# Queries and keys projected transposed, stacks in four transfers, routing in three parts: an attention and experts layer

### What is the reference?

```python
xn = _layernorm(x)
q, k, v = heads(xn @ Wqkv.T)                       # 16 heads, head size 8
q = q * cos + _rotate_half(q) * sin                # the same for k
scores = einsum('bhqd,bhkd->bhqk', q, k) / sqrt(8) # kept where j <= i and |i - j| <= 64
attn = softmax(scores) @ v
ffn = sum over e of w_e * (gelu(xn @ w1[e] + b1[e]) @ w2[e] + b2[e])   # w_e: softmax of the top 2 gates
return x + attn @ Wproj.T + bproj + ffn
```

### What does the change do?

The projection makes the weights stationary and the tokens moving, so that its result has the 128 channels on the partitions and 256 tokens on the free axis, one half for the even and one for the odd members of each rotated pair; the transposes and their tile go. Weights are put in that order once on GpSimd. The tables of cosines and sines are transposed likewise. ScalarE writes the high part twice; the stack's axes are swapped and six transfers become four; loads stand ahead of those of the values in the queue. Routing works in three parts, of 16, 24 and 24 tiles, and scatters begin after the first; from unit 0 on they wait for transposed scores. Steps of preparation begin 20 instead of 22 units ahead; the expert stage and the values use other PSUM banks.

```diff
-FIRST = -22
-SOON = 12
-ROUTE = 18
-SPREAD = (1.0, 1.7, 2.6, 2.1)
+FIRST = -20
+RT = (0, 16, 40, NT)
+NRT = len(RT) - 1
+def routed(k):
+    return FIRST + 4 * ((BT.index(RT[k + 1]) - 2) // 2)
+ROUTE = routed(NRT - 1)
+SPREAD = (2.0, 1.05, 1.05, 1.05)
...
-    middle = ((("add", 20), ("out", -4), ("mput", 4), ("residual", -8)), (("hi", 19),),
-              (("norm_y", -6), ("rest", 18), ("mget", 2), ("expand", 2)), (("rope", 21), ("mid", 17)))
-    late = ((("turn_qk", 20), ("lo", 16), ("write", 16)), (("turn_o", -5), ("msplit", 7), ("write", 15)),
-            (("qk", 22), ("turn_y", -6)), (("lo", 17), ("vload", 5), ("load", 13), ("proj", -7), ("turn_m", 5)))
+    middle = ((("rest", 16), ("out", -4), ("mput", 4), ("residual", -8), ("mid", 16)), (("rope", 19),),
+              (("norm_y", -6), ("mget", 2), ("expand", 2)), (("add", 17), ("hi", 17)))
+    late = ((("qk", 20), ("lo", 16)), (("turn_o", -5), ("msplit", 7), ("write", 15)),
+            (("turn_y", -6),), (("load", 13), ("vload", 5), ("proj", -7), ("turn_m", 5)))
...
+    def scatters(q):
+        nonlocal moved, due
+        due += (SPREAD[q % 4] if q >= 0 else 2.0) if q >= routed(0) + 8 else 0
+        while moved < 2 * NT and moved < due:
+            order.append(("scatter", moved // 2, moved % 2, q))
+            moved += 1
...
+        if q >= 0:
+            scatters(q)
         put(late, q)
...
-    Dst = [nc.dram_tensor(f"stack_{i}", (2, 6, P, 256), bf16).ap() for i in range(3)]
+    Dst = [nc.dram_tensor(f"stack_{i}", (6, 2, P, 256), bf16).ap() for i in range(3)]
...
-        sp = sb("sp", [P, 2, 2, 3, 256], bf16)
+        sp = sb("sp", [P, 2, 4, 512], bf16)
...
-            return (7, 4)[n] if n < 2 else 6 - n % 2
+            return (7, 4)[n] if n < 2 else 6
... write
-                    for d0, n in ((0, 3), (3, 2), (5, 1)):
-                        e.dma_start(Dv[0, :, d0:d0 + n, :], sp[:, s, 0, 0:n, :]).then_inc(d_w[b % 3], 16)
-                    for d0, n, s0 in ((0, 3, 0), (3, 2, 1), (5, 1, 2)):
-                        e.dma_start(Dv[1, :, d0:d0 + n, :], sp[:, s, 1, s0:s0 + 1, :].broadcast_to(
-                            (P, n, 256))).then_inc(d_w[b % 3], 16)
+                    for r, d0, n0, n in ((slice(0, P), 0, 2, 4), (slice(0, 64), 4, 0, 8), (slice(64, P), 4, 4, 4),
+                                         (slice(64, P), 8, 0, 4)):
+                        e.dma_start(D[r, d0:d0 + n, :], own[r, n0:n0 + n, :]).then_inc(d_w[b % 3], 16)
... load
-                        Dv = Dst[b % 3][i].rearrange("s (d h) t -> (s d) (h t)", h=16)
+                        Dv = Dst[b % 3].rearrange("s o (a d h) t -> a (s o) d (h t)", a=2, h=16)[i]
...
-                    for t in range(2):
-                        c0 = (2 * b + t) * P
-                        k = e.matmul(ps[:, 5, t * 256:(t + 1) * 256], xnT[:, c0:c0 + P], wq_s[:, 0:256], start=True,
-                                     stop=True, skip_group_check=True)
+                    c0 = 2 * b * P
+                    for o in range(2):
+                        k = e.matmul(ps[:, 5, o * 256:(o + 1) * 256], wq_s[:, o, :, :].rearrange("p n h -> p (n h)"),
+                                     xnT[:, c0:c0 + 256], start=True, stop=True, skip_group_check=True)
...
-                elif what == "turn_qk":
-                    b = a[0]
-                    e.wait_ge(v_rc, b + 1)
-                    for t in range(2):
-                        for i in range(2):
-                            k = e.transpose(ps[:, 6, i * 256 + t * P:i * 256 + (t + 1) * P],
-                                            rc[:, t * 256 + i * P:t * 256 + (i + 1) * P], identf)
... rope, add, rest
                     if b:
-                        e.wait_ge(v_rc, b)
+                        e.wait_ge(a_hi, b)
+                        e.wait_ge(v_rr, b)
-                    e.tensor_tensor(rc[:], ra[:], rb[:], ALU.add).then_inc(v_rc, 1)
+                    e.tensor_tensor(ra[:], ra[:], rb[:], ALU.add).then_inc(v_rc, 1)
-                    e.tensor_tensor(rr[:, b % 2, :].rearrange("p (a t) -> p a t", a=2),
-                                    ps[:, 6, :].rearrange("p (a t) -> p a t", a=2), sp[:, b % 2, :, 0, :],
-                                    ALU.subtract).then_inc(v_rr, 1)
+                    e.tensor_tensor(rr[:, b % 2, :], ra[:], sp[:, b % 2, 2, :], ALU.subtract).then_inc(v_rr, 1)
... hi
-                    e.activation(sp[:, b % 2, :, 0, :], ps[:, 6, :].rearrange("p (a t) -> p a t", a=2),
-                                 ACT.Copy).then_inc(a_hi, 1)
+                    e.activation(sp[:, b % 2, 2:4, :], ra[:].unsqueeze(1).broadcast_to((P, 2, 512)), ACT.Copy).then_inc(a_hi, 1)
... scatter
-                    e.wait_ge(e_sc, min(unit_, NU))
+                    if q < 0:
+                        e.wait_ge(e_sc, q + AHEAD + 1)
+                    else:
+                        e.wait_ge(e_st, q + 1)
```

More of the change, by code:

```diff
@@ L100, in norm_late @@
             order.append(("pack", q // 3 // 2, q // 3 % 2))
[L102 to L105, removed]
+        for k in range(NRT):
+            for part in {0: (0,), 1: (1,), 3: (2,), 4: (3, 4), 5: (5,), 7: (9,)}.get(q - routed(k), ()):
+                order.append(("route", k, part))
         if q == ROUTE + 9:
@@ L150, in schedule @@
         put(middle, q)
+        for k in range(NRT):
+            if q - routed(k) == 6:
+                order.extend([("route", k, 6), ("route", k, 7)])
         if q < -AHEAD and (q - FIRST) % 2:
@@ L154, in schedule @@
             order.append(("scores", q + AHEAD))
+        if q >= 0:
+            scatters(q)
         put(late, q)
+        for k in range(NRT):
+            if q - routed(k) == 5:
+                order.append(("count", k))
         maxima(q)
@@ L349, in attention_moe_kernel @@
         d_o, d_one = semaphore("d_o"), semaphore("d_one")
-        e_xt, e_vg, e_rt, e_qk, e_qt, e_sc, e_mt, e_st = (semaphore("e_" + n) for n in (
-            "xt", "values", "route", "qk", "qkT", "scores", "maxT", "scoresT"))
+        e_xt, e_vg, e_rt, e_qk, e_sc, e_mt, e_st = (semaphore("e_" + n) for n in (
+            "xt", "values", "route", "qk", "scores", "maxT", "scoresT"))
         e_pv, e_ot, e_yt, e_pr, e_xs, e_up, e_dn = (semaphore("e_" + n) for n in (
@@ L373, in attention_moe_kernel @@
         LOADS_C = 16
+        WRITES = 4 * 16
         LOADS_K = 3 * 16
@@ L413, in batch, with v3, by_tile, by_gate @@
             return u // 2 if u < 4 else (u - 4) // 3 + 2
[L415 to L422, removed]
+        def v3(ap):
+            return ap.rearrange("p (t e) -> p t e", e=NE)
+        def by_tile(ap, m):
+            return ap.unsqueeze(1).broadcast_to((P, m, NE))
+        def by_gate(ap, m):
+            return ap.unsqueeze(2).broadcast_to((P, m, NE))
+        def counts(k, i):
+            m = (RT[k + 1] - RT[k]) * NE
+            return ps[:, 5, 64 + 224 * i:64 + 224 * i + m]
         def qk_rows(i, g, n, s, hh, c0, w):
@@ L589, in _ @@
                 elif what == "count":
+                    k_ = a[0]
                     e.wait_ge(p_cb, 1)
-                    e.wait_ge(p_rt, 6)
+                    e.wait_ge(p_rt, 10 * k_ + 6)
                     for sem, v in b5:
                         e.wait_ge(sem, v)
-                    e.matmul(ps[:, 5, :], upper if a[0] else onesb, Mb[:], start=True, stop=True,
-                             skip_group_check=True).then_inc(e_rt, 1)
-                    b5 = [(v_rt, 11 if a[0] else 10)]
+                    for i, mat in enumerate((onesb, upper)):
+                        k = e.matmul(counts(k_, i), mat, Mb[:, RT[k_] * NE:RT[k_ + 1] * NE], start=True, stop=True,
+                                     skip_group_check=True)
+                    k.then_inc(e_rt, 1)
+                    b5 = [(v_rt, 11 * k_ + 11)]
                 elif what == "qk":
@@ L756, in _ @@
                     s = i % 2
-                    bk = 4 + s
+                    bk = 4 + 2 * s
                     e.wait_ge(a_gel, 4 * i + 4)
-                    for sem, v in (b5 if s else b4):
+                    for sem, v in (b6 if s else b4):
                         e.wait_ge(sem, v)
@@ L831, in _ @@
                 elif what == "route":
-                    part = a[0]
-                    if part == 0:
[L834 to L837, removed]
-                    elif part == 1:
[L839 to L842, removed]
+                    k, part = a
@@ new lines, in _ @@
+                    u0, u1 = RT[k], RT[k + 1]
+                    m, own = u1 - u0, slice(u0, u1)
+                    g, w = slice(u0 * NE, u1 * NE), slice(0, (u1 - u0) * NE)
+                    rt, rs_ = 11 * k, 1 + 2 * k
+                    if part == 0:
+                        e.wait_ge(v_gate, BT.index(u1))
+                        if k:
+                            e.wait_ge(v_rs, rs_)
+                        e.reduce_max(m1[:, own], v3(G[:, g]), AX.X).then_inc(v_rt, 1)
+                        e.wait_ge(v_rt, rt + 1)
```

(40 more changed lines are left out.)

172 lines of the change are left out of this document (81 added, 91 removed).

### What did one profiled run look like?

How to read it: one execution, slowest core, us unless ns; L and a number is a source line. 1 busy time by engine, 2 the same in 40 slices (tenths; PEclk the granted TensorE clock), 3 DMA queues, 4 the chain that set the end, 5 groups by cost and what they waited for, 6 DMA issues and landing times.

```text
span 705.0 us, 26265 instructions
## 1 busy us (share of the span) xinstructions
PE 636.2 (90%) x10175; PEld 511.2 (73%) x10175; DVE 466.3 (66%) x1270; ACT 357.8 (51%) x681; POOL 371.8 (53%) x461
## 2 busy tenths in 40 slices
PE   6778999887898999899989899999999999998874
PEld 2556777565566766677657899999989999996652
DVE  7888886999777787778877444445444444436763
ACT  1345776554464666466546344444444444446551
POOL 1784251446666777678640454545454545553443
PEclk9699999999998999999999999999999999999997
DMA  8688879757778877777677877787777777874987
GB/s 258 194 202 239 234 193 227 194 168 212 221 225 224 224 211 217 205 219 219 190 194 221 253 241 240 235 245 236 241 228 228 232 242 236 244 234 132 312 263 229
DMA packets 156235, 157.92 MB, mean 224 GB/s; under 512 B 20224, under 2 KB 131096, under 8 KB 156112
## 3 DMA queue, kind: packets, MB, share of 16 engines
q1 hardware_dynamic: 141576, 135.29, 67.5%
q0 software_dynamic: 8416, 17.51, 7.2%
q10 hardware_dynamic: 6120, 3.43, 1.8%
HBM read 102.19 MB, written 58.61 MB: 228 GB/s over the span
## 4 chain that ended last, share of the span: by engine, by line
PE 64%; DVE 13%; DMA 9%; issue 6%; SPq 3%; POOL 3%; ACT 0%; ACTq 0%; POOLq 0%; DVEq 0%
PE ps L763 16%; PE ps L750 15%; PE ps L698 6%; DVE mx L1003 5%; PE ps L633 5%; PE ps L606 3%; PE ps L640 3%; PE ps L682 3%; DMA QK<-stack 2%; PE ps L736 2%; PE ps L675 2%; PE ps L617 2%; DMA xn<-chosen_y 2%; PE ps L726 2%; PE ps L671 2%
## 5 line engine op out<-in xcount | busy, mean ns | idle before, releaser
L1291 POOL DMA_INDIRECT chosen_y<-xn,to x135 | 129.6, 960 | 134.6 <-DVE xn L1065 110.3
L1003 DVE TENSOR_REDUCE mx<-ps 128x8 f32<-128x1024 f32 x128 | 156.4, 1222 | 65.3 <-PE ps L640 63.6
L1198 ACT ACTIVATE hb<-ps,xn 128x256 f32<-128x256 f32 x284 | 113.2, 461 | 141.2 <-PE ps L750 141.2
L1176 ACT ACTIVATE PT<-ps 128x1024 f32<-128x1024 f32 x128 | 131.1, 1024 | 86.7 <-PE ps L682 82.8
L1285 POOL DMA_INDIRECT slots_x<-xn,pos x128 | 125.6, 981 | 61.1 <-issue 34.0
L763 PEld LDWEIGHTS ps<-xn,hb 128*128 128x128 f32 x1080 | 131.1, 192 | 3.7 <-ACT hb L1198 0.4
L763 PE MATMUL ps<-xn,hb 128*128 128x128 f32 x1080 | 132.1, 275 | 0.3 <-DVE xn L1059 0.3
L750 PE MATMUL ps<-xn 128*128 128x256 f32 (+1 forms) x568 | 128.5, 369 | 0.0
L750 PEld LDWEIGHTS ps<-xn 128*128 128x128 f32 x568 | 99.1, 190 | 9.9
L698 PE MATMUL ps<-PT,V 128*32 128x64 f32 (+1 forms) x3072 | 85.5, 243 | 2.8 <-issue 1.2
L1059 DVE TENSOR_TENSOR xn<-ps,xn 128x256 f32<-128x256 f32 x71 | 29.1, 410 | 68.7 <-PE ps L763 68.1
(11 more groups left out here) (148 smaller groups left out, 870.1 us busy)
## 6 DMA issues: line engine op xcount, KB each, us to landing
xn<-experts SPq DMA_DIRECT2D x71, 578.0 KB, 3.9
QK<-stack SPq DMA_DIRECT2D x128, 192.0 KB
stack<-sp SPq DMA_DIRECT2D x64, 192.0 KB
xn<-slots_x SPq DMA_DIRECT2D x64, 132.0 KB
stack<-sp SPq DMA_DIRECT2D x64, 128.0 KB
xn<-chosen_y SPq DMA_DIRECT2D x32, 256.0 KB, 4.8
stack<-sp SPq DMA_DIRECT2D x64, 64.0 KB
Vc<-values SPq DMA_DIRECT2D x32, 128.0 KB
```

The costliest lines, as they stand in the source:

```text
L1003: e.tensor_reduce(mo[:, :, :, c, t], ps[:, 0:2, :].rearrange("p g (h k) -> p g h k", k=P), AX.X, ALU.max, negate=True).then_inc(v_mx, 1)
L1176: e.activation(PT[:, u % 2, :], ps[:, stb(u):stb(u) + 2, :].rearrange("p c k -> p (c k)"), ACT.Exp, scale=SCALE).then_inc(a_exp, 1)
L1198: e.activation(hb[:, s, c, 0:m], ps[:, 2 * s + c // 2, (c % 2) * SL:(c % 2) * SL + m], ACT.Gelu, bias=b1b[:, i % NW, c:c + 1]).then_inc(a_ ...
L1291: e.indirect_dma_start(out=Ys, out_offset=bass.IndirectOffsetOnAxis(ap=to[:, i % 4, j:j + 1], axis=0), in_=yb[:, i % 4, j, :], in_offset=N ...
```

### How fast was the old version?

| what | value |
|---|---|
| time, median of 3 runs | 709.11 us (702.74 to 710.61) |
| the profiled execution: its own time, its span | 706.8 us, 705.0 us |
| busy: TensorE, weight loads | 636.2 us, 511.2 us |
| busy: VectorE, ScalarE, GpSimd | 466.3 us, 357.8 us, 371.8 us |
| mean granted TensorE clock | 0.965 of full speed |
| mean DMA rate, bytes | 224 GB/s, 157.92 MB |
| chain that ended last | TensorE 64%, VectorE 13%, DMA 9% |

### What was expected?

TensorE was taken to set the pace of the attention stage. Transposes of 21.1 us and a wait of 8.5 us made 29.6; three quarters, 22 us, off 709.1 gave 687 us, range 672 to 701.

### What happened to the run time?

New time over old: 1.047, so slower.

The changed kernel takes 741.6 us (median of 10 runs, 735.0 to 746.7) where the kernel before takes 710.3 us beside it (702.7 to 716.8): a ratio of 1.047, 95% interval 1.042 to 1.052. By the medians it is 31 us slower. The profiled execution has a span of 741.0 us, against 705.0 us. Some executions of one kernel come out more than 1.5% above its fastest, whatever was changed, and a difference that only such executions show is not counted.

A forecast was written before the change was run, and what follows sets the result against it.

The forecast's parts named there:

- What TensorE no longer does there should mostly come off the end.: Attention stage, before the experts near 385 us: TensorE sets the pace, so its saved work mostly shortens the whole time.
- The sum: Attention stage on TensorE: 21.1 us for 128 transposes plus 8.5 us waiting for VectorE's rotated tile, together 29.6 us.
- three quarters of the 29.6: Share of the TensorE saving kept, 22 us, since some transposes filled waiting time and stacks get less time to land.
- I count these two as nothing together: Routing in thirds and earlier, thinner scatters, 125.6 us of GpSimd either way: no net effect on the time.
- The stacks keep their bytes.: Write and load of the stacks of queries and keys: the same bytes as before, with no cost counted for it.
- Two fewer steps of preparation may save 2 us.: Preparation ahead of the first batch: may save 2 us, which the first third of the routing may take back.
- The strongest way to slower: Low-part copy behind two scatters on GpSimd, stacks late, 26 batches losing 1.3 us each: 743 us; slower by over 1%, 0.10.

### Why was the prediction wrong?

It forecast 687 us, from 672 to 701, and gave slower 1 chance in 10. The time is 741.6 us, where the kernel before takes 710.3 us.

The main cause: the way on which the queries and keys of a batch (256 tokens) get from the projection to their scores (rotation, three-way split, the copy of the low part on GpSimd, write to DRAM, load) became what the attention waits for, and the change made that way slower while it took work off TensorE. At first GpSimd holds it up: with scatters from unit -4 on, beside normalisation and the routing's thirds, the load of the tenth batch is issued 28.2 us later than before, and GpSimd makes over half of the chain of waits from 60 to 135 us. Later the DMA queue paces a part of it, at 11.24 us to a batch from 285 to 315 us. Putting back a stack layout that loads from plain rows, and the old order of the loads, took the ratio from 1.047 to 1.029; with the routing, the scatters and the old steps between projection and stack put back as well it was 1.0145, so that about two thirds of the loss are these. In TensorE's own account, the profiled execution lost the 21.4 us of the transposes, stood idle for 40.0 us more, and took 17.4 us longer for the products that stayed, at a mean granted clock of 0.939 instead of 0.965: 36.0 us in all.

- "What TensorE no longer does there should mostly come off the end." This is the step that failed. TensorE's busy share of 31.95 to 33.78 us in windows of 35 was read as: the stretch is bound by TensorE. It was, by little: the other loops lay close beneath. Already before the change the transfers of the stacks made 31% of the chain of waits from 285 to 315 us, and 10% from 180 to 360 us. The sum took off 29.6 us, 21.1 for the transposes and 8.5 for the wait ahead of them. With the transposes gone and nearly all else as before, a batch got 0.9 us shorter before the routing and the scatters (29.6 us over 32 batches are 0.92, so the term itself was sized well), but over the whole kernel 23.8 us of the 29.6 came back as waits before the scores, for stacks, for maxima and without a shown cause, and the products that stayed took 11.3 us longer, which the sum had at nothing. That kernel took 717.0 us, 1.0145 of the one before. The forecast kept three quarters of the 29.6; none was kept.
- "I count these two as nothing together", of routing in thirds and earlier scatters. With scatters put late again the tenth batch's load came 14 us sooner, with whole routing as well 7 us more, of the 28.2 lost. The prediction looked at how much GpSimd has to do in all, which is nearly the same (130.7 us of scatters instead of 125.6), and not at what else stands in its queue at that time: the normalisation of later tiles, and the copy that a stack waits for. Undone without the rest they do not give that back at the end: late scatters took 736.8 us instead of 741.6, and with whole routing as well 734.4. Scatters put late stand denser, 7.4 to a batch instead of 5.15, and beside the slow loads later batches lose it again, 5.6 and 11.4 us from batch 11 to batch 28.
- "The stacks keep their bytes." True, and not the price. Each transfer of a load takes the queue 780 ns instead of 423, with 12 blocks of 4 rows as source instead of 48 rows; and loads of values behind it add 1 us to the circuit. With layout and order put back the kernel took 731.2 us, the largest step that one run gave; which of the two gave more was not tried. That the price counts only where the chain goes round the queue is likely but not shown: with the old steps between projection and stack, the lowest execution with the slow loads took 714.6 us, where those with plain loads took 716.6 to 718.0, but three others took 725.6 to 736.1. The page DMA: Bandwidth & Descriptors of the Trainium skill (Why a DMA increments its semaphore by 16 and not by 1) says that a transfer is spread over as many engines, up to 16, as divide the slowest axis of both sides, which by my estimate would be 12 here and 16 before. No view here shows the engines of one transfer.
- "Two fewer steps of preparation may save 2 us." The changed kernel does start 2.4 us earlier with its first batch, but the steps between projection and stack were shortened with it. With plain loads, whole routing and late scatters, the kernel with the projection 20 units ahead and the last three copies of the split in one step took 725.6 us, and with 22 units and the old steps 717.0 us: the shortened way, with two units less slack, costs 8.6 us.
- A new wait was not foreseen: the projection stands 18.4 us in 26 pieces until ScalarE has copied the transposed maxima out of the same PSUM bank. Taken away by moving the projection one unit later, it gave 4.2 us, within what the intervals leave open.
- The strongest way to slower was named as stacks that land late behind scatters on GpSimd, 743 us, by 1.3 us in each of 26 batches. Its mechanism is what the trace shows, but only for the first ten batches, which lose 28.2 us; that its time is right is luck.

What stays open: with the transposed projection, plain loads, and routing, scatters and way as before, the kernel is still 1.0145 of the one before. In its profiled execution TensorE stood idle for 20.6 us more and its remaining products took 11.3 us longer, against 21.4 us of transposes saved, but what started the waits is not shown. The lead of 2.5 us at the tenth batch is lost beside the block of the routing, and 4.5 us more among the scatters. There GpSimd's queue adds up to 10.6 us to a batch, which sets a floor; it does not explain 11.8 us from batch 12 to batch 28, against 11.5 before. That the high part is written twice (1049 ns on ScalarE instead of 592) and that values use one PSUM bank remained in that kernel, with some smaller edits; none was tried alone.

### What carries over to other kernels?

Where one engine is busy nine tenths of a stretch, look for the loops just beneath before counting its saved work as time: add up one round of each in-order queue, its waits for landings included, and compare it with the time of a round. Look also whether the work that stays keeps its length: here it took 17.4 us longer on TensorE, at a lower mean granted clock. Work that is moved on a queue holds up what stands behind it there at that time, so read the queue's neighbours in the timeline and not its total. And price a transfer by what it takes its queue to issue as well as by its bytes: one more axis in the source of a load took 1.5 us more of the queue for each batch here, and putting it back, with the order of the loads, gave 10 us.

### What did the runs show of the hardware?

- A transfer of the same 192 KB took its queue 423 ns with 48 plain rows as source and 780 ns with 12 blocks of 4 rows (medians of 128), and 423 ns again when the layout was put back.
- On the page DMA: Bandwidth & Descriptors (Issuing engines are not separate DMA queues) the Trainium skill calls the time to initiate a DMA usually small beside the DMA itself. For a single transfer this agrees here, 0.78 us of issue against 4.70 us from the start of the last issue to the landing; but a load is four of them in a row, and their 3.2 us of issue stand in the chain.
- A wait of 16.2 us in 26 pieces, taken away by moving the projection one unit later, came back by 11.5 us in four other waits of the same engine.
- 32 products of the scores took TensorE 1.31 us at a granted clock of 0.50 (the lower level) and 0.81 us at 1.00; in the 10 us before the slow window it had been busy for 4.45 us.
- Scatters on GpSimd, one behind the other, stood 1.26 to 1.28 us apart, 0.96 to 0.97 us of it busy.
